# Attention weight loads issued from ScalarE's queue instead of SyncE's

## The diff under test

The loads of the units (`load_use`, `load_wv`, `load_wo` in `unit`) are issued by ScalarE from its queue, after `out_hi` of the unit before and ahead of the unit's exponentials, with the waits that they had. The loads ahead of the first unit and the transposing transfers stay with SyncE.

```diff
@@ -486,19 +486,9 @@
 
             def unit(it, n, final):
                 nxt = n + 1
-                if n == NT - 2 and not final:
-                    sp.wait_ge(proj_done, it * NF + (group_index("v", A, NT - 1, 0) + EARLY + 1))
-                    load_wv(it + 1)
-                for r in loads_in(n):
-                    if not final or r < NU - EARLY_USES:
-                        load_use(it, r)
                 if nxt < UNITS or not final:
                     for g in range(G):
                         turn(it, nxt, g)
-                if n == 1:
-                    load_wo(it, B)
-                if n == NT + 2 and not final:
-                    load_wo(it + 1, A)
 
             for it in range(PAIRS - 1):
                 for n in range(UNITS):
@@ -730,6 +720,27 @@
             move_row(1, mod_rows)
             square_root(1, NORM_PARTS[0][1])
             layer_norm(0, 0, 1, ln_f)
+
+            def load_use(it, r):
+                kind, hd, n, half = USES[r % NU]
+                pair = it + r // NU
+                slot = (r + EARLY_USES) % RING
+                if r >= RING - EARLY_USES:
+
+                    act.wait_ge(proj_done, it * NF + (last_group(r - RING) + EARLY + 1))
+                act.dma_start(w_raw[:, slot, :, :], W3[:, :, bass.ds(columns(kind, hd, n, pair), P)]
+                             ).then_inc(w_loaded[slot], 16)
+
+            def load_wv(pair):
+                for hd in (A, B):
+                    act.dma_start(wv_raw[:, hd, :, :], W3[:, :, bass.ds(columns("v", hd, 0, pair), P)]
+                                 ).then_inc(wv_loaded, 16)
+
+            def load_wo(pair, hd):
+                act.wait_ge(wo_ready, (pair * 2 + hd) * G + G)
+                part = bass.ds(pair * (2 * G * D) + hd * G * D, G * D)
+                act.dma_start(wo_raw[:, :, :], w_o[part, :].rearrange("(g p) n -> p g n", p=P)
+                             ).then_inc(wo_loaded, 16)
 
             def project_hi(it, kind, hd, n, half):
                 f = group_index(kind, hd, n, half)
@@ -820,6 +831,16 @@
                 fill = None if final and fill[1] == N else fill
                 if i > 0:
                     out_hi(it, n - 1)
+                if n == NT - 2 and not final:
+                    act.wait_ge(proj_done, it * NF + (group_index("v", A, NT - 1, 0) + EARLY + 1))
+                    load_wv(it + 1)
+                for r in loads_in(n):
+                    if not final or r < NU - EARLY_USES:
+                        load_use(it, r)
+                if n == 1:
+                    load_wo(it, B)
+                if n == NT + 2 and not final:
+                    load_wo(it + 1, A)
                 if i < NT - 1:
                     (few_keys if i + 1 < NT // 2 else many_keys)(it, n + 1, fill)
                     if fill_v(hd, i):
```

## The program it belongs to

```python
h = _layernorm(x, axis=-1) * (1 + ca) + sa          # x: 1024 x 512
qkv = h @ w_qkv                                     # 512 x 6144
scores = jnp.einsum('bqhgd,bkhd->bhgqk', q, k) * scale
bias = -slopes[:, :, None, None] * sqrt_dist
bias = jnp.where(rel[None, None] >= 0, bias, -jnp.inf)
attn = jax.nn.softmax(scores + bias[None], axis=-1)
out = jnp.einsum('bhgqk,bkhd->bqhgd', attn, v).reshape(B, S, NH * D)
x = x + ga * (out @ w_o)
h = _layernorm(x, axis=-1) * (1 + cb) + sb
x = x + gb * ffn(h)                                 # 4-bit weights, dequantized
```

## Where the time went without the edit

| what | value |
|---|---|
| time, median of 3 runs | 1104.41 us (1104.23 to 1106.26) |
| profiled execution | 1103.83 us, its span 1102.0 us |
| mean granted TensorE clock | 0.995 of full speed |
| TensorE matmul busy | 1065.2 us (97%) |
| VectorE busy | 811.8 us (74%) |
| ScalarE busy | 575.8 us (52%) |
| GpSimd busy | 461.2 us (42%) |
| SyncE's DMA queue (q1) | 124.98 MB, 54.2% of 16 engines' span |
| ScalarE's DMA queue (q10) | 4.84 MB, 1.3% |
| chain that ended last | PE 81%, DVE 12%, issue 2%, DMA 1%, ACT 1%, SPq 1%, POOL 1% |

### Its profile

The page is one execution under the profiler, slowest core; times in us unless marked ns, Lnnn a source line. Parts: engine busy times, 40 slices in busy tenths (PEclk is TensorE's granted clock), DMA queues, the critical chain, the costliest instruction groups (busy, mean ns, idle before and its releaser), DMA issues.

```text
span 1102.0 us, 15609 instructions
## 1 busy us (share of the span) xinstructions
PE 1065.2 (97%) x5076; PEld 812.5 (74%) x5076; DVE 811.8 (74%) x1820; ACT 575.8 (52%) x1091; POOL 461.2 (42%) x415
## 2 busy tenths in 40 slices
PE   6899999999999999999999999999999889999998
PEld 3688777777887777778777777887776447777786
DVE  6577768784777688667767784877588588888876
ACT  3266557663666466556646663766477442223212
POOL 2372525452534355443435462526241224444421
PEclk9899999999999999999999999999999999999999
DMA  7237755873756476728664784556447943333132
GB/s 261 79 86 153 135 118 112 166 140 75 154 117 138 97 156 130 139 69 153 126 141 90 164 147 98 125 117 127 101 87 128 204 102 68 78 68 83 43 95 77
DMA packets 396459, 130.81 MB, mean 119 GB/s; under 512 B 332924, under 2 KB 385660, under 8 KB 396380
## 3 DMA queue, kind: packets, MB, share of 16 engines
q1 hardware_dynamic: 393692, 124.98, 54.2%
q10 hardware_dynamic: 2688, 4.84, 1.3%
HBM read 52.17 MB, written 2.10 MB: 49 GB/s over the span
## 4 chain that ended last, share of the span: by engine, by line
PE 81%; DVE 12%; issue 2%; DMA 1%; ACT 1%; SPq 1%; POOL 1%; DVEq 0%; ACTq 0%
PE ps L1307 15%; PE ps L1309 15%; PE ps L1308 15%; PE ps L1413 5%; PE ps L1414 5%; PE ps L1415 5%; PE ps L1426 5%; PE ps L1427 5%; PE ps L1428 5%; DVE znib L1218 2%; PE ps L1534 2%; PE ps L1535 2%; PE ps L1536 2%; DVE znib L1215 1%; DVE dif L1220 1%
## 5 line engine op out<-in xcount | busy, mean ns | idle before, releaser
L755 ACT ACTIVATE rows<-rows,low 128x128 f32<-128x128 f32 (+7 forms) x256 | 196.1, 766 | 93.9 <-DVE low L1074 93.5
L1074 DVE CUSTOM_DVE_ANT_0 rows<-ps,sdist,consts 128x128 f32<-128x128 f32 (+7 forms) x256 | 204.0, 816 | 55.0 <-PE ps L1309 53.3
L1095 DVE SCALAR_TENSOR_TENSOR p<-rows,inv_up,p 128x128 f16<-128x128 f32 (+5 forms) x192 | 179.0, 933 | 19.1 <-ACT p L772 16.5
L772 ACT ACTIVATE p<-rows,inv_up 128x128 f16<-128x128 f32 (+5 forms) x192 | 148.1, 771 | 55.4 <-DVE inv_up L1088 55.2
L608 POOL TENSOR_SCALAR rows<-rows,inv_up 128x128 f32<-128x128 f32 (+3 forms) x64 | 52.5, 821 | 277.6 <-DVE inv_up L1088 277.6
L1307 PE MATMUL ps<-k_hi,q_hi 128*128 128x512 f32 (+4 forms) x384 | 141.5, 369 | 3.7 <-DVE k_lo L1056 2.9
L1307 PE MATMUL ps<-h_hi,w_hi 128*128 128x512 f32 x320 | 128.9, 403 | 4.0 <-DVE h_lo L964 4.0
L1309 PE MATMUL ps<-k_hi,q_lo 128*128 128x512 f32 (+4 forms) x384 | 131.3, 342 | 0.0
L1308 PE MATMUL ps<-k_lo,q_hi 128*128 128x512 f32 (+4 forms) x384 | 131.0, 341 | 0.0
L1308 PE MATMUL ps<-h_lo,w_hi 128*128 128x512 f32 x320 | 126.8, 396 | 0.0
L1309 PE MATMUL ps<-h_hi,w_lo 128*128 128x512 f32 x320 | 126.6, 396 | 0.0
(11 more groups left out here) (144 smaller groups left out, 2347.2 us busy)
## 6 DMA issues: line engine op xcount, KB each, us to landing
w_raw<-w_qkv_dram SPq DMA_DIRECT2D x72, 256.0 KB, 3.4
wo_raw<-w_o_dram SPq DMA_DIRECT2D x8, 1024.0 KB, 5.8
wmod<-w_mod_dram ACTq DMA_DIRECT2D x4, 1024.0 KB, 7.6
q<-gate_q_dram SPq DMA_DIRECT2D x40, 64.0 KB, 2.3
q<-up_q_dram SPq DMA_DIRECT2D x40, 64.0 KB, 3.6
qd<-down_q_dram SPq DMA_DIRECT2D x10, 256.0 KB, 3.2
x<-x_dram SPq DMA_DIRECT2D x8, 256.0 KB, 3.8
wv_raw<-w_qkv_dram SPq DMA_DIRECT2D x8, 256.0 KB, 3.9
```

Source lines behind the costliest of these rows:

```text
L755: nc.scalar.activation(e, e, ACT.Exp, scale=-1.0, bias=low[:, i % 2, g:g + 1], accum_out=rowsum[:, i % 2, g:g + 1]).then_inc(exp_done, 1)
L772: ins = nc.scalar.activation(pair_of(h, 0, w), row_of(h, w), ACT.Copy, scale=inv_up[:, i % 2, g:g + 1])
L1074: dve.tensor_tensor_reduce(out=halves(row_of(h, w), nb), in0=ps[:, bank:bank + nb, 0:wb], in1=halves(sdist[:, S - w:S], nb), scale=consts[ ...
L1095: dve.scalar_tensor_tensor(out=pair_of(h, w, 2 * w), in0=row_of(h, w), scalar=inv_up[:, i % 2, g:g + 1], in1=pair_of(h, 0, w), op0=ALU.mul ...
```

## A guess before measuring

TensorE was taken to bound the attention units; ScalarE's wait in unit 1 costs 1.2 us per pair, 4.7 in four, 2.6 after gaps, nothing for transposes: from 1104.5 to 1107.0 us, range 1103.4 to 1111.5.

## On the chip

The kernel now needs 0.78% more time.

The changed kernel takes 1113.74 us (median of 7 runs, 1111.18 to 1117.70), the kernel before, run beside it, 1106.18 us (7 runs, 1103.73 to 1107.11). The ratio on record is 1.0078, with a 95% interval of 1.0065 to 1.0090 (the two medians alone would give 1.0068): slower by about 8 us.

What follows compares the result with a forecast made beforehand.

Steps and rivals of the forecast that it cites:

- The direction: Whole kernel: slower by over 0.2% was given 0.50, within 0.2% 0.43, faster by over 0.2% 0.07.
- TensorE bounds the attention units, so taking the loads out of SyncE's order wins nothing.: Attention units, 100 to 840 us: taking weight loads out of SyncE wins at most the 1.12 us TensorE leaves idle.
- ScalarE, blocked until GpSimd has split the output weights, starts unit 1's first exponential some 3.7 us late.: Unit 1 of each pair: waiting for GpSimd's low parts moves ScalarE's first exponential from 280.02 to near 283.9 us.
- That delay reaches TensorE as 1.2 us per pair, some 4.7 us in all, of which the gaps give back a bit under half.: Output product after unit 1's wait: o_lo ends near 294.3, TensorE wants it at 293.12; 2.6 us of 4.7 stay.
- the rival that the prediction named, that the gaps swallow the whole delay: Ahead of the output product: gaps absorb all 3.7 us, kernel unchanged at 1104.5 us; within 0.2% was given 0.43.
- Nothing for the transposes.: Transposing transfers, left on SyncE: the forecast added no time for them.

## Review

### Why the prediction was wrong

The direction was right and the time was not: 1107.0 us was predicted, in a range up to 1111.5, and 1113.74 us was measured, 7.6 us above the kernel before where 2.6 us had been forecast. That the direction came out was luck: the loss came by another way than the one predicted.

- **TensorE bounds the attention units, so taking the loads out of SyncE's order wins nothing.** This held. TensorE was busy for 738.88 of 740.00 us there before, and no kernel with loads moved to ScalarE came out faster.
- **ScalarE, blocked until GpSimd has split the output weights, starts unit 1's first exponential some 3.7 us late.** This held: 3.45 us of waiting in the pair looked at, 13.9 us over the four pairs. (ScalarE's idle time was read as about a third of the stretch from 100 to 840 us; it was 292.8 of 740 us, two fifths, so it had more gaps to give than the prediction thought.)
- **That delay reaches TensorE as 1.2 us per pair, some 4.7 us in all, of which the gaps give back a bit under half.** This failed. The profile shows the next high part of the output (o_hi) only 1.3 us late instead of 3.7 us, since ScalarE had gaps in that unit, and its low part ready 0.8 us before TensorE wants it. With nothing but ScalarE's waits added to the kernel before, it took 1105.49 us, a ratio of 1.0003: the waits cost nothing. On this path the rival that the prediction named, that the gaps swallow the whole delay, was the right one.
- **"Nothing for the transposes."** This is the step that carried the miss, a term put at nothing without a reason. The main cause of the measured 0.78% is the 1 MB load of the next pair's first output weights. From ScalarE's queue it is issued at the start of unit 10 (each pair of heads takes 16 units, 0 to 15), while that unit's four transposing transfers are in flight; in SyncE's queue it stood behind them and behind the next four. In the pair where the loss was largest the last of the four, issued 0.9 us behind the load, then took 8.8 us to land instead of 4.0, and TensorE's attention product came 2.57 us after the matmul before it instead of 0.23 us; in the three pairs that have this load the product lost 2.8 us in one profile and 3.6 us in another. Issued one unit later from the same queue, the load lets the ratio fall from 1.0078 to 1.0030; and with the other output-weight load back on SyncE, the same step of one unit takes it from 1.0055 to 1.0013. Both times it is worth about 0.45%, 5 us, and the intervals of the two kernels lie apart.

The smaller loads, 256 KB each, are nearly innocent alone: with them on ScalarE's queue and only the output weights back on SyncE the kernel took 1106.34 us, a ratio of 1.0006. They make single transposing transfers late too (8.4 us in unit 6, where three of them are issued together), but there the transfers were ready some 6 us before TensorE needs them, and 1.8 us of that was left. Beside the large load they may add to its loss: with only the output weights moved the kernel took 1111.57 us, a ratio of 1.0047, and unit 10 lost 1.1 us in the profile of that kernel, where the changed kernel lost 2.8 and 3.6 us; the ratios' intervals just touch (up to 1.0066 there, from 1.0065 here). In unit 10 that margin was 2.5 to 3.9 us in the kernel before, the smallest of all units in each of the first three pairs. A small price of the smaller loads shows at the start: from the first attention product to that of unit 3 the six profiles with them on ScalarE's queue take 33.4 to 33.9 us, the four without 33.1 us; in the changed kernel that is 0.6 us.

The Trainium skill, in the page "DMA: Bandwidth & Descriptors", section "Issuing engines are not separate DMA queues", says that DMAs issued by different engines "will ultimately run on the same 16 DMA engines and interleave with each other". The trace is in line with it: 8.8 us of landing for the transfer that the load ran beside, 2.8 to 4.0 us where the load stood behind all four.

What stays open: the waits in unit 10 that the profiles show are 2.8 and 3.6 us, and moving that load is worth about 5 us. The other output-weight load, in unit 1, seems to add about 0.2% (1.0030 with it and 1.0013 without, 1.0078 and 1.0055), but the intervals overlap, and no profile shows a wait in unit 1 or 2 that would account for it. Three things were not separated: the second queue itself, the earlier issue, and the place among the four transfers. With the load in SyncE's queue ahead of the next unit's transfers the kernel took 1105.58 us (1.0001), but there it was issued 6.8 us after unit 10's first transfer and behind all four, not 3.7 us after the first and ahead of the last. Moved to unit 11 on ScalarE's queue, it likewise stood behind the last of that unit's transfers, besides meeting a larger margin (5.1 to 6.1 us before).

Single profiles also differ where the load has no part. Of the 9.5 us by which the two profiled executions differ, 2.7 us arose ahead of the first attention product, where TensorE ran longer at the lower of its two clock levels (1.2 instead of 2.4 GHz): the mean granted clock from 20 to 60 us was 0.83 instead of 0.91. The kernel with the load of unit 10 moved to unit 11 has the changed kernel's program up to there; its profile had 0.91 and reached that product at 67.36 us, the kernel before at 67.41 us. So that part differs between executions.

In units 12, 14 and 15 of the last pair, where nothing is loaded for a next pair, TensorE waited for the transposes 5.2 us instead of 2.4 us, and the stretch at a granted clock of 0.50 lay behind the last of these waits (883.6 to 887.1 us) instead of ahead of it (870.3 to 873.7 us). With the smaller loads alone on ScalarE's queue, no slower in its times than the kernel before, the profile shows 4.0 us of such waits and the low stretch behind them too (877.7 to 881.1 us). So the 2.5 us by which these units are longer cannot be charged to the large load from one profile of each.

### What to carry to other kernels

An engine's program is also an order of transfers: a large load that the same engine issues behind small urgent transfers cannot get ahead of them, and issued by another engine it can run beside them. Before moving transfers to another engine's queue, read for each unit how long before their use the urgent transfers land, and keep the large loads away from the unit where that margin is smallest; here one unit later took back about 5 of the 8 us. A wait on an engine that is not the bottleneck, 12 us in all, cost nothing here.

### What the runs showed that was not expected

DMA issues on ScalarE's queue did not stand behind the activations ahead of them in the program: the small load of unit 1, which follows o_hi in the program, was issued at 280.98, two microseconds before that o_hi started (282.99), while ScalarE was busy with the four activations before it. Where o_hi had to wait for TensorE, the load came no earlier than o_hi (both at 316.00). So the issues themselves (0.37 to 0.54 us each) need not take time from ScalarE's computing.

Transposing transfers are sensitive to what runs beside them: over the whole run the longest took 6.1 us from issue to landing before and 9.1 us after, while the median went only from 3.6 to 3.8 us.
